# First attention in pairs of tiles on TensorE, and the inverse sums read by ScalarE

### What does this kernel compute?

```python
q = (latent @ wq.T).reshape(B, S_q, H, D)        # B=2, S_q=64, H=16, D=64
k = (inputs @ wk.T).reshape(B, S_kv, HK, D)      # S_kv=1024, HK=4
v = (inputs @ wv.T).reshape(B, S_kv, HK, D)
q = rmsnorm(q, q_norm_w)
k = rmsnorm(k, k_norm_w)
...
scores = jnp.einsum('bkgqd,bksd->bkgqs', q, k)
attn = jax.nn.softmax(scores.astype(jnp.float32), axis=-1)
out = jnp.einsum('bkgqs,bksd->bkgqd', attn, v)
return out @ wo.T
```

### Which lines change?

In the first attention TensorE goes by pairs of tiles: transposes of the odd tile of two pairs back, scores of two tiles, transposes of the even tile of the pair before, then (from pair 3) two parts of values. VectorE takes two maxima in a row between its copy of the odd and its copy of the even tile; ScalarE alternates copies and exponentials. Tile 15 is transposed into the two halves of a scores tensor. The copy of the inverse sums goes from VectorE to ScalarE in both attentions; the second keeps its order otherwise.

```diff
--- before.py
+++ after.py
@@ -218,6 +218,10 @@
             if l == 0:
                 return pt[:, (i // 2) % 4, :, at + x * T:at + (x + 1) * T]
             return pt[:, (i // 2) % 4, 4 * x:4 * x + 4, at:at + P]
+
+        def turned(l, i, x):
+
+            return (bank_a, bank_b)[x] if l == 0 and i == TILES - 1 else tr_ps[x][:]
 
         def moe_bank(n):
 
@@ -509,13 +513,13 @@
                 pe.wait_ge(sem("exp0"), i + 1)
                 if i == 0:
                     pe.wait_ge(sem("kn0"), NCTX)
-                else:
+                elif i < TILES - 1:
                     pe.wait_ge(sem("pt_even0"), i)
                     pe.wait_ge(sem("pt_odd0"), i)
                 for kt in range(NKEY):
                     for x in range(2):
                         at = slice(64 * x, 64 * x + 64)
-                        mm = pe.transpose(tr_ps[x][:, kt * T:(kt + 1) * T],
+                        mm = pe.transpose(turned(0, i, x)[:, kt * T:(kt + 1) * T],
                                           prob[at, i % 3, kt * P:(kt + 1) * P], ident[at, at])
                         if kt == NKEY - 1:
                             mm.then_inc(sem("p_turn0"), 1)
@@ -532,7 +536,7 @@
                         pe.wait_ge(sem(("kn0", "v1")[l]), NCTX)
                     for j in range(4):
                         kt = 4 * hf + j
-                        mm = pe.transpose(tr_ps[hf][:, j * P:(j + 1) * P],
+                        mm = pe.transpose(turned(1, i, hf)[:, j * P:(j + 1) * P],
                                           prob[:, i % 3, kt * P:(kt + 1) * P], ident)
                     mm.then_inc(sem(f"p_turn{l}"), 1)
 
@@ -579,19 +583,46 @@
                 if part == 3:
                     mm.then_inc(sem(f"pv{l}"), 1)
 
-            def attention(l):
+            def attention0():
+
+                last = TILES // 2
+                for p in range(1, last):
+                    if p >= 2:
+                        p_turn(0, 2 * p - 3)
+                    score(0, 2 * p)
+                    if p == 1:
+                        p_turn(0, 0)
+                    score(0, 2 * p + 1)
+                    if p >= 2:
+                        p_turn(0, 2 * p - 2)
+                    if p >= 3:
+                        g, hf = divmod(p - 3, 2)
+                        if hf == 0:
+                            inv_spread(0, g)
+                        pv(0, g, 2 * hf)
+                        pv(0, g, 2 * hf + 1)
+                p_turn(0, TILES - 3)
+                pv(0, 2, 2)
+                p_turn(0, TILES - 2)
+                p_turn(0, TILES - 1)
+                pv(0, 2, 3)
+                inv_spread(0, 3)
+                for part in range(4):
+                    pv(0, 3, part)
+
+            def attention1():
                 for i in range(TILES + 6):
-                    if i < TILES and (l == 1 or i >= 2):
-                        score(l, i)
-                    if l == 1 and i == 1:
+                    if i < TILES:
+                        score(1, i)
+                    if i == 1:
                         v1_mm(14, 15)
                     if 2 <= i < TILES + 2:
-                        p_turn(l, i - 2)
+                        p_turn(1, i - 2)
                     if i >= 6:
                         g, part = divmod(i - 6, 4)
                         if part == 0:
-                            inv_spread(l, g)
-                        pv(l, g, part)
+                            inv_spread(1, g)
+                        pv(1, g, part)
 
             oT_flat = oT[:].rearrange("p k b t -> p (k b t)")[:, 0:D]
 
@@ -630,7 +661,7 @@
             k_turn(NCTX // 2 - 1)
             score(0, 1)
 
-            attention(0)
+            attention0()
 
 
             loaded(pe, "wo0")
@@ -713,7 +744,7 @@
             k1_mm(7)
             v1_mm(13)
 
-            attention(1)
+            attention1()
 
             def wvo_mm(k):
 
@@ -852,16 +883,44 @@
                     act.wait_ge(sem("wkv_split1"), 2)
                 if i >= 8 and i % 4 == 0:
                     act.wait_ge(sem(f"pv{l}"), i // 4 - 1)
-                act.activation(pt_half(l, i, 0), tr_ps[0][:].rearrange("p (k q) -> p k q", k=(NKEY, 4)[l]),
+                act.activation(pt_half(l, i, 0), turned(l, i, 0).rearrange("p (k q) -> p k q", k=(NKEY, 4)[l]),
                                ACT.Copy).then_inc(sem(f"pt_even{l}"), 1)
 
-            def attention(l):
-                for i in range(TILES + 2):
-                    if i >= 2:
-                        pt_even(l, i - 2)
+            def inv_read(l, g):
+
+                act.wait_ge(sem("inv_spread%d" % l if g == 3 else "pv%d" % l), g + 1)
+                if g >= 1:
+                    act.wait_ge(sem(f"pv_read{l}"), g)
+                n = (D, P)[l]
+                act.activation(inv_all[:, 0:n], inv_bank(g)[:, 0:n], ACT.Copy).then_inc(sem("inv_all"), 1)
+
+            def attention0():
+                for p in range(TILES // 2 + 1):
+                    if p >= 5 and p % 2 == 1:
+                        inv_read(0, (p - 5) // 2)
+                    if p >= 2:
+                        pt_even(0, 2 * p - 3)
+                    if p < TILES // 2:
+                        exp(0, 2 * p)
+                    if p >= 1:
+                        pt_even(0, 2 * p - 2)
+                    if p < TILES // 2:
+                        exp(0, 2 * p + 1)
+                pt_even(0, TILES - 1)
+                inv_read(0, 2)
+                inv_read(0, 3)
+
+            def attention1():
+                for i in range(TILES + 4):
+                    if i >= 10 and i % 4 == 2:
+                        inv_read(1, (i - 10) // 4)
+                    if i == TILES + 3:
+                        inv_read(1, 3)
+                    if 2 <= i < TILES + 2:
+                        pt_even(1, i - 2)
                     if i < TILES:
-                        exp(l, i)
-                    if l == 1 and i < 2:
+                        exp(1, i)
+                    if i < 2:
                         v1_copy(14 + i)
 
             loaded(act, "wkv0")
@@ -1073,20 +1132,11 @@
                     dve.wait_ge(sem("wkv_split1"), 2)
                 if i >= 8 and i % 4 == 0:
                     dve.wait_ge(sem(f"pv{l}"), i // 4 - 1)
-                dve.tensor_copy(pt_half(l, i, 1), tr_ps[1][:].rearrange("p (k q) -> p k q", k=(NKEY, 4)[l])
+                dve.tensor_copy(pt_half(l, i, 1), turned(l, i, 1).rearrange("p (k q) -> p k q", k=(NKEY, 4)[l])
                                 ).then_inc(sem(f"pt_odd{l}"), 1)
 
-            def inv_read(l, g):
-
-                dve.wait_ge(sem("inv_spread%d" % l if g == 3 else "pv%d" % l), g + 1)
-                if g >= 1:
-                    dve.wait_ge(sem(f"pv_read{l}"), g)
-                n = (D, P)[l]
-                then(dve, dve.tensor_copy(inv_all[:, 0:n], inv_bank(g)[:, 0:n]), "inv_all", 4 * l + g + 1)
-
             def pv_read(l, g):
-                if g != 3:
-                    inv_read(l, g)
+                dve.wait_ge(sem("inv_all"), 4 * l + g + 1)
                 dve.wait_ge(sem(f"pv{l}"), g + 1)
                 b, hf = divmod(g, 2)
                 if l == 0:
@@ -1100,22 +1150,36 @@
                                                        scratch[:, T:2 * T], ALU.add, ALU.add),
                          "pv_read1", g + 1)
 
-            def attention(l):
+            def attention0():
+                for p in range(1, TILES // 2 + 1):
+                    if p >= 5 and p % 2 == 1:
+                        pv_read(0, (p - 5) // 2)
+                    if p >= 2:
+                        pt_odd(0, 2 * p - 3)
+                    if p < TILES // 2:
+                        row_max(0, 2 * p)
+                        row_max(0, 2 * p + 1)
+                    pt_odd(0, 2 * p - 2)
+                    if p % 2 == 0:
+                        inv_sum(0, (p - 2) // 2)
+                pt_odd(0, TILES - 1)
+                pv_read(0, 2)
+                pv_read(0, 3)
+
+            def attention1():
                 for i in range(TILES + 7):
-                    if i < TILES and (l == 1 or i >= 2):
-                        row_max(l, i)
-                    if l == 1 and i == 1:
+                    if i < TILES:
+                        row_max(1, i)
+                    if i == 1:
                         k1_lo(14)
                         k1_lo(15)
                         dve.tensor_tensor(x_bias[:], xs[:], row("bo1"), ALU.add).then_inc(sem("x_bias0"), 1)
                     if 2 <= i < TILES + 2:
-                        pt_odd(l, i - 2)
+                        pt_odd(1, i - 2)
                     if i >= 5 and i % 4 == 1 and i < TILES + 4:
-                        inv_sum(l, (i - 5) // 4)
+                        inv_sum(1, (i - 5) // 4)
                     if i >= 10 and i % 4 == 2:
-                        pv_read(l, (i - 10) // 4)
-                    if i == TILES + 3:
-                        inv_read(l, 3)
```

(1 more changed line is left out.)

### Where does the old version spend its time?

One profiled execution on the slowest core, in us unless ns is written; L12 is line 12 of the kernel. 1 busy time (PEld: TensorE's weight loads), 2 busy tenths in 40 slices (PEclk: granted clock), 3 DMA queues, 4 the chain that ended last, 5 costly groups with the idle time before them and its releaser, 6 DMA issues.

```text
span 222.8 us, 4195 instructions
## 1 busy us (share of the span) xinstructions
PE 200.8 (90%) x1610; PEld 153.7 (69%) x1610; DVE 150.0 (67%) x316; ACT 115.0 (52%) x229; POOL 30.8 (14%) x39
## 2 busy tenths in 40 slices
PE   0899999799999989999999989999999874889993
PEld 0576888345565657888788967877777763679992
DVE  2464684588686863388589889977876543476774
ACT  3563757789676650265571878967676022012210
POOL 1249995600000000100000000000000000000000
PEclk9999999999999999999999999999999997699999
DMA  6996000000000001930000006970006400000000
GB/s 194 386 404 256 0 3 3 0 0 3 0 3 3 0 3 18 393 157 0 1 0 3 1 0 206 445 337 6 0 3 216 187 0 1 0 0 3 0 3 24
DMA packets 4034, 18.17 MB, mean 82 GB/s; under 512 B 808, under 2 KB 1712, under 8 KB 2992
## 3 DMA queue, kind: packets, MB, share of 16 engines
q1 hardware_dynamic: 4016, 17.91, 21.0%
HBM read 17.78 MB, written 0.13 MB: 80 GB/s over the span
## 4 chain that ended last, share of the span: by engine, by line
PE 77%; DVE 11%; ACT 6%; issue 3%; DMA 2%; POOL 0%; SPq 0%; DVEq 0%
PE bank L390 11%; PE wide L607 7%; PE wide L501 7%; PE bank L535 7%; PE wide L480 6%; PE bank L607 6%; PE bank L569 6%; PE bank L576 3%; PE bank L518 3%; PE bank L784 3%; PE bank L408 2%; DVE nmx L1049 2%; PE bank L425 2%; PE bank L602 2%; DMA wkv_raw<-in_wkv 2%
## 5 line engine op out<-in xcount | busy, mean ns | idle before, releaser
L1049 DVE TENSOR_REDUCE nmx<-wide 128x1 f32<-128x1024 f32 x32 | 39.2, 1224 | 12.4 <-PE wide L480 6.9
L845 ACT ACTIVATE prob<-wide,nmx 128x1024 f32<-128x1024 f32 x32 | 35.7, 1116 | 6.4 <-DVE nmx L1049 6.1
L855 ACT ACTIVATE pt<-bank 128x512 f32<-128x512 f32 x32 | 19.1, 597 | 15.6 <-PE bank L518 8.6
L324 POOL TENSOR_TENSOR sm<-sm,half 128x1 f32<-128x1 f32 x8 | 4.4, 554 | 146.8 <-DVE sm L982 140.5
L1076 DVE COPY pt<-bank 128x512 f32<-128x512 f32 x32 | 21.8, 682 | 3.6 <-PE bank L518 1.9
L480 PE MATMUL wide<-kT,qT 64*128 64x512 f32 x64 | 18.1, 641 | 1.4 <-ACT prob L845 0.8
L607 PEld LDWEIGHTS bank<-zT,wgu 128*128 128x128 f32 x136 | 17.5, 192 | 2.0 <-issue 1.4
L607 PE MATMUL bank<-zT,wgu 128*128 128x128 f32 x136 | 18.0, 276 | 0.8 <-DVE hid L1324 0.7
L390 PE MATMUL bank<-wkv_hi,ctx_hi 128*128 128x512 f32 x32 | 12.3, 468 | 6.6 <-ACT ctx_hi L872 6.6
L518 PEld LDWEIGHTS bank<-consts,prob 64*128 64x128 f32 x256 | 10.3, 138 | 10.3 <-issue 10.3
L535 PE MATMUL bank<-consts,prob 128*128 128x128 f32 x128 | 16.9, 274 | 0.5 <-ACT vals L825 0.5
(11 more groups left out here) (197 smaller groups left out, 386.6 us busy)
## 6 DMA issues: line engine op xcount, KB each, us to landing
wgu<-in_wgu SPq DMA_DIRECT2D x1, 2304.0 KB, 15.8
wdn<-in_wdn SPq DMA_DIRECT2D x1, 2176.0 KB, 7.8
w<-in_w SPq DMA_DIRECT2D x2, 1024.0 KB, 7.5
wgu<-in_wgu SPq DMA_DIRECT2D x1, 2048.0 KB, 9.3
ctx_raw<-in_ctxT SPq DMA_DIRECT2D x3, 512.0 KB, 8.9
wkv_raw<-in_wkv SPq DMA_DIRECT2D x2, 512.0 KB, 6.5
wq<-in_wq SPq DMA_DIRECT2D x1, 1024.0 KB, 8.0
wo<-in_wo SPq DMA_DIRECT2D x1, 1024.0 KB, 12.3
```

The lines of the kernel that those rows point to most:

```text
L845: act.activation(prob[:, i % 3], scores(l, i)[:], ACT.Exp, bias=nmx[:, l, i:i + 1], accum_out=sums[:, l, i:i + 1]).then_inc(sem(f"exp{l}"), 1)
L855: act.activation(pt_half(l, i, 0), tr_ps[0][:].rearrange("p (k q) -> p k q", k=(NKEY, 4)[l]), ACT.Copy).then_inc(sem(f"pt_even{l}"), 1)
L1049: dve.tensor_reduce(nmx[:, l, i:i + 1], scores(l, i)[:], AX.X, ALU.max, negate=True).then_inc(sem(f"nmx{l}"), 1)
```

### How fast was the old version?

| | |
|---|---|
| median of 3 runs | 224.08 us (222.1 to 224.38) |
| profiled execution | 224.75 us, span 222.8 us |
| mean granted TensorE clock | 0.985 of full speed, 1.00 in every 5 us from 45 to 90 us |
| busy over the span | PE 90%, DVE 67%, ACT 52%, POOL 14% |
| first attention, tile 0's scores to the product with wo (L640) | 40.81 to 87.55 us |
| one maximum, one exponential (L1049, L845) | 1224 ns, 1116 ns |
| one transpose copy by ACT, by DVE (L855, L1076) | 597 ns, 682 ns |
| last group's values alone (L569 x32), four parts one behind the other | 3.45 us |
| transposes of tile 3 to scores of tile 6, start to start | 0.55 us (51.35 to 51.90) |
| one copy of the inverse sums (L1085), 256 columns | 416 ns |

### Did it help?

Run time went up by 0.78%.

The changed kernel takes 224.69 us, median of 20 runs (223.42 to 226.14); the kernel before 222.74 us, median of 20 (221.56 to 225.85). The ratio is 1.0078, 95% interval 1.005 to 1.0107, so the change costs about 1.7 us. The ratios leave out the runs of a slower state, over 1.5% above the fastest, which the medians include.

A forecast was written before the change was run, and what follows sets the result against it. The prediction took VectorE's chain to bound tiles 2 to 6 and TensorE the tiles from 6 on; 2.3 (opening) + 0.8 (stalls) - 1.4 (steady pairs) - 0.4 (end) = +1.3 us, about 225.3 us, between 222.7 and 227.6.

The forecast's parts named there:

- the pair order of the opening: Tiles 2 to 6, first attention: a second maximum makes a pair 4.84 us for 3.70, 2.3 us lost over two pairs.
- The steady part: Pairs with values products: two engine phases fewer, 4.83 us for 5.12 a pair, 1.4 us back over about five pairs.
- TensorE as the limit from tile 6 on: First attention before the change: from tile 6 TensorE bounds the time, 2.56 us a tile, 5.12 a pair.
- VectorE's chain through two maxima: Steady pairs of the first attention: this chain also takes 4.84 us a pair, so the pairs have no slack.
- The stall behind ScalarE's copy: Inverse sums stand behind ScalarE's exponential and VectorE waits for them ahead of its copy: 0.4 us in each of two pairs.
- The end: Last tiles of the first attention: about 0.4 us saved, since tile 15 no longer waits for the transpose banks.
- the fifth pair: One of the about five steady pairs over which 1.4 us were to come back.
- The second attention: Limited by TensorE, with ScalarE idle ahead of its copies: no change.

### Why was the prediction right in its sum, with errors that cancelled?

The forecast was 225.3 us from 224.08, +1.3 us; measured was +1.7 us by the ratio (222.74 to 224.69 us by the medians). The direction holds, and so does the main reason, but a loss that the forecast did not know and a gain that it set too small nearly cancelled: that the sum came out is in part luck. So is the absolute figure, since the 224.08 us under it was a median of three runs, and 20 runs of the same kernel gave 222.74.

**The main cause: the pair order of the opening, through VectorE and then through the clock.** The changed kernel is slower because tiles 2 to 5 are taken in pairs before there are values products to fill TensorE's time. With those tiles alone put back one by one the kernel took 221.89 us, ratio 0.9952 to the kernel before, where the full change has 1.0078. The cost has two parts:

- *Order.* With the clock at 1.00 in both, the stage from tile 2's scores to the product with wo takes 43.15 us with the opening in pairs and 41.39 us with it one by one: 1.76 us. Here the changed kernel had useless products in TensorE's two long waits, and the other one only tiles 2 to 5 put back. The forecast said that a second maximum, 1.14 us, comes between a pair's scores and the copy that releases the next transposes, for 4.84 us a pair in place of 3.70, and 2.3 us lost over two pairs. Measured were 4.77 us in the second pair and 5.40 in the first, because tile 3's maximum also waits for scores that wait for tile 1's exponential. Tile 2's to tile 6's scores went from 7.39 to 10.17 us, a loss of 2.78. Right in mechanism, 0.5 us short in size. (Of these 2.78 us about 1.1 did not come back: with the single opening tile 6's to tile 8's scores take 6.33 us for 5.23, as tile 7's scores then wait 0.79 us for tile 5's exponential ahead of the first values.) TensorE's waits for the copy went from 1.0 us to 3.8 us, in two pieces of 2.02 and 1.79 us.
- *Clock.* The forecast assumed full clock all through. After those two waits, with one group of two scores and transposes between them, the granted clock was 0.50 to 0.52 of full speed from about 54 to 57.6 us. With useless products put into the two waits and nothing else changed, the clock stayed at 1.00, the stage fell from 44.66 to 43.15 us, and the kernel took 223.26 us, ratio 1.0014. So 1.5 us of the loss hung on the clock that followed the waits, and not on the waits themselves. (In the trace of the changed kernel the stretch from tile 6's scores on is 1.6 us longer than with the waits filled.) This is the step that the forecast lacked. The Trainium skill, "TensorE: Matmul & The Clock Gate", section "Part 1: The HAM clock gate (the "warmup" mystery)", says that TensorE's clock gate passes 2.4 GHz when the engine has been busy and 1.2 GHz when it has been idle; the 0.50 of the windows is the lower of the two, and it was applied to work that followed the idle time.

**The steady part gained more than was forecast.** The forecast had 4.83 us a pair for 5.12, and 1.4 us over five pairs, of which four, about 1.1 us, lie ahead of tile 14's scores. Measured were 4.80 us, so the price of a steady pair was right. But with the waits filled, tile 6's to tile 14's scores took 20.17 us for 21.86, a gain of 1.7, and this with the cost of one of ScalarE's copies of the inverse sums in it. Of it 0.8 us came in the first pair alone (5.23 us for 6.02): the forecast took TensorE as the limit from tile 6 on, but there the kernel before still waited 0.23 us for VectorE's copy, and the next transposes came 1.36 us after tile 6's scores, where the steady part has 0.96. VectorE's chain through two maxima, forecast at 4.84 us, did not hold TensorE up.

**The stall behind ScalarE's copy was much smaller.** Forecast were 0.4 us in each of two pairs. VectorE did idle 0.99 us for ScalarE's copy of the inverse sums, but TensorE was then busy with two tiles' scores. With the copy back on VectorE and all else as changed, these pairs were 0.14 and 0.15 us shorter, and that kernel took 224.61 us, ratio 1.0081, no different. The term was too large by about 0.5 us: it took a delay of VectorE for a delay of TensorE.

**The end gained more.** Forecast were 0.4 us, and about 0.3 for the fifth pair. From tile 14's scores to the product with wo the time fell from 13.79 to 12.72 us, by 1.07: one pair's saving, and waits of 0.51 us (for VectorE's copy) and 0.21 us (for its inverse sums) that are gone. No run changed the end alone.

Taken together, with the clock at 1.00 (the waits filled) the part from tile 6's scores on takes 32.89 us for 35.65: a gain of 2.76, where the forecast had 1.4 + 0.4 - 0.8 = 1.0. The account of the trace: +2.8 for the opening's order, +1.6 for the clock, -2.8 for the rest, +1.6 in all. The forecast: +2.3, 0, -1.0, +1.3. It came near the sum because the missing losses, 1.6 for the clock and 0.5 in the opening, and the missing gain of 1.8 stand against each other.

The second attention, forecast as unchanged, is so: from the product with wo of the first attention to that of the second TensorE takes 88.18 us after and 88.20 before.

What stays open: how the 1.65 us that the stage gains with the single opening divides between the fewer changes of product and the removed waits was read from one trace and not run by itself; the times give 1.1 us, interval 0.3 to 1.8. Four of the ten runs of that kernel had a lower mean granted clock (0.981 to 0.984 for 0.992) than the one that was profiled, and why is not known. Nor is it known which of the two waits has to be filled to keep the clock up.

### What carries over to other kernels?

Merging phases of one engine saves its changes of mode, but it also lengthens the chain through the others; check the stretch where the merged engine has nothing to fill the wait with, and start there in single steps (here that gained 2.8 us on the change, though the joint between single and paired tiles took 1.1 us). Where an order makes TensorE wait in long pieces, give the work behind them a price at the lower clock as well. And a delay of one helper engine counts only once it reaches the bottleneck: follow it to the next instruction of that engine before it goes into the sum.

### What did the runs show of the hardware that I had not expected?

- The clock fell to 0.50 of full speed behind waits of 2.02 and 1.79 us with two tiles' scores and transposes between them. In the kernel before, whose longest wait in this stage is 0.8 us, it stayed at 1.00, and so it did with the two waits filled by products (1.99 us for a group of four).
- The low clock came behind the second wait in one execution (54 to 57.6 us) and behind the first in another whose opening has the same order (50 to 53.3 us). Its cost was 1.4 to 1.6 us at either place.
- In both kernels it fell once more near 187 us, at the end of a wait of 2.46 us before and 2.19 us after, for 6.8 us; in the three other profiled kernels this stretch began between 184.7 and 190 us and lasted 3.4 us, with waits of 2.19 to 2.47 us ahead of it. The part from the product with wo to the end took 135.1 to 135.3 us in the two with the long stretch and 133.5 to 133.9 us in the three with the short one, so whole spans of single executions can't be compared.
